# Values copied by tile into blocks, experts in two groups of tiles, weights spread through memory

## The edit

Values are computed by tiles (111 rows, 256 columns, in layer 2 with the 8 gate columns beside them), copied by ScalarE into `vrow`, whose zeros and ones are set once, and from there by one DMA for each image and parity into `vbd`. The combine weights of a group of tiles, (0, 1) or (2), are turned, stored to memory and read back spread over 128 partitions, in three parts. The experts run for group 0 and then for group 1, each with a bank of its own that is cleared by a product with zeros. Attended rows are turned by transposes and added by VectorE. The choice of the two gates moves from GpSimd to VectorE. Layer 1 projects queries and keys in two batches and layer 2 in three (before: three and two). The warm-up products have 400 columns instead of 512. ScalarE has one Exp at the start. The patch weights come in three parts. The calls are in a new order.

```diff
-BATCHES = (((0,), (1,), (2,)), ((0, 1), (2,)))
+BATCHES = (((0, 1), (2,)), ((0,), (1,), (2,)))
+GROUPS = ((0, 1), (2,))
+PARTS = ((0, 1), (1, 3), (3, 8))
-IDLE = 512
+IDLE = 400
...
+            def send_values(L, t):            # sync engine
+                sp.wait_ge(v_sb, 2 * (TILES * L + t + 1))
...
+                for i in range(IN_TILE[t]):
+                    for g in range(2):
+                        sp.dma_start(vbd[UPPER * g:UPPER * g + S, IMAGE0[t] + i, :, :, :],
+                                     vrow[S * i:S * (i + 1), t, g, :, :, :]).then_inc(in_v[t], 16)
+            def spread_weights(k):            # sync engine
+                n0, n1 = COLS[k]
+                sp.wait_ge(c_sb, GROUPS[k][-1] + 1)
+                sp.dma_start(kept[:, n0:n1], combT[0:E, n0:n1]).then_inc(in_kept[k], 16)
+                sp.wait_ge(in_kept[k], 16)
+                for q, (e0, e1) in enumerate(PARTS):
+                    sp.dma_start(cb[:, e0:e1, n0:n1], kept[e0:e1, n0:n1].partition_broadcast(P)).then_inc(in_cb[k][q], 16)
...
+            send_values(0, 0)
+            send_values(0, 1)
+            send_values(0, 2)
+            send_values(1, 0)
+            send_values(1, 1)
+            spread_weights(0)
+            send_values(1, 2)
+            spread_weights(1)
...
-            def values(L, p):                 # TensorE
-                for i in range(2):
-                    n0 = S * (2 * p + i)
-                    for c in range(DC):
-                        for g in range(2):
-                            last = pe.matmul(bank(b)[q0:q0 + S, i * P:(i + 1) * P], tT[L][:, c, n0:n0 + S],
-                                             w[:, c, 2 * D + P * g:2 * D + P * (g + 1)], start=(c == 0), stop=(c == DC - 1))
+            def values(L, t):
+                for c in range(DC):
+                    last = pe.matmul(bank(b)[0:m, 0:cols], tT[L][:, c, n0:n0 + m], w[:, c, 2 * D:2 * D + cols], start=(c == 0), stop=(c == DC - 1))
...
             def attend(L, p):
-                pe.wait_ge(v_sb, 2 * (pair_no(L, p) + 1))
+                for t in TILES_OF_PAIR[p]:
+                    pe.wait_ge(in_v[t], 16 * 2 * IN_TILE[t] * (L + 1))
...
-            def add_attended(p):              # TensorE, a product with a part of the identity
-            def gates(t):
-            def spread_weights(e):
-                pe.matmul(bank(SPREAD[e])[:, 0:NTOK], selw[:, e, :], combS[0:LO_ROW + E, :], start=True, stop=True).then_inc(sp_ps, 1)
+            def clear(k):
+                pe.matmul(bank(SUM[k])[:, 0:DC * (n1 - n0)], nought[:, 0:P], nought[:, 0:DC * (n1 - n0)], start=True, stop=True)
+            def experts(k, e):
+                pe.wait_ge(xw_made, E * k + e + 1)
                 for c in range(DC):
+                    to = bank(SUM[k])[:, c * (n1 - n0):(c + 1) * (n1 - n0)]
                     for i in range(DC):
-                        last = pe.matmul(bank(SUM[c])[:, 0:NTOK], we[:, i, e * D + c * P:e * D + (c + 1) * P], xw[:, e, i, :],
+                        last = pe.matmul(to, we[:, i, e * D + c * P:e * D + (c + 1) * P], xw[:, e, i, n0:n1],
...
+            def offsets(k):
+                for c in range(DC):
+                    pe.matmul(bank(SUM[k])[:, c * (n1 - n0):(c + 1) * (n1 - n0)], be[:, c * P:(c + 1) * P], combT[:, n0:n1],
...
             project(1)
-            turn_outputs(3)
-            gates(0)
             values(1, 0)
+            turn_outputs(0, 3)
+            queries(1, 0)
+            keys(1, 0)
             project(2)
             turn_tokens(1, 1)
...
-            def weighted(e):                  # VectorE
+            def weighted(k, e):
+                dve.wait_ge(in_cb[k][[q for q, (e0, e1) in enumerate(PARTS) if e0 <= e < e1][0]], 16)
+                dve.tensor_tensor(xw[:, e, :, n0:n1], tT[1][:, :, n0:n1], cb[:, e, n0:n1].unsqueeze(1).to_broadcast([P, DC, n1 - n0]),
...
+            def add_attended(p):
+                dve.wait_ge(a_ps, PAIRS + p + 1)
+                dve.tensor_tensor(to, src, to, ALU.add).then_inc(at_made, 1)
             def sum_out(t):
-                if t == 0:
-                    dve.wait_ge(ex_ps, DC * E)
+                dve.wait_ge(ex_ps, E * (k + 1))
+                dve.wait_ge(at_made, ADDED[t])
```

More of the change, by code:

```diff
@@ L43 @@
 BOTH = UPPER + S
+GAP0 = 32
 RG = 2
@@ L50 @@
 PAIRS_OF_TILE = ((0,), (1, 2), (2, 3))
-BATCHES = (((0,), (1,), (2,)), ((0, 1), (2,)))
+ADDED = tuple(ps[-1] + 1 for ps in PAIRS_OF_TILE)
+BATCHES = (((0, 1), (2,)), ((0,), (1,), (2,)))
 GAIN_ROW = 96
@@ L58 @@
 BANK = 512
-LO_ROW, AGAIN_ROW = 32, 64
-WROWS = AGAIN_ROW + E
-IDLE = 512
+GROUPS = ((0, 1), (2,))
+COLS = tuple((ROW0[ts[0]], ROW0[ts[-1] + 1]) for ts in GROUPS)
+PARTS = ((0, 1), (1, 3), (3, 8))
+IDLE = 400
 VW = HD + 1
-C_GO, C_BIAS, C_BV, C_KM, C_SIGN, C_WG, C_SEL, C_ID, C_END = np.cumsum([0, 2 * FC, 8, 2 * DC, HG, 1, DC * E, E, P]).tolist()
+C_GO, C_BIAS, C_BV, C_KM, C_SIGN, C_ID, C_END = np.cumsum([0, 2 * FC, 8, 2 * DC, HG, 1, P]).tolist()
 R_POS, R_ADD, R_G2, R_BO = range(4)
 SCORES, OUT, SUM = (0, 1), 2, (3, 4)
[L71 to L84, removed]
+PIXELS = ((0, 1), (5, 6), (1, 7))
+STAT = (1, 1, 1)
+EMBED = (0, 3, 0)
+OUTPUTS = ((3, 7, 6, 4), (7, 6, 5, 6))
+TURNED = ((4, 6, 4), (5, 4, 3))
+QUERIES = ((3, 3), (6, 5, 5))
+KEYS = ((7, 5), (5, 4, 6))
+VALUES = ((5, 6, 7), (3, 6, 6))
+PROBS = (((4, 6), (5, 7), (4, 6), (3, 4)), ((7, 4), (5, 7), (6, 5), (6, 5)))
+PROJECT = (5, 7, 7)
+WEIGHTS = (3, 7, 4)
+BACK = (7, 5, 7)
 def vit_layer(nc, a):
@@ L156, in vit_layer @@
         chosen = sb("chosen", [FULL, TILES, TOP + 1, E])
[L157 to L161, removed]
+        comb = sb("comb", [FULL, TILES, P])
+        nought = sb("nought", [P, DC * max(n1 - n0 for n0, n1 in COLS)], F32R)
+        combT = sb("combT", [P, NTOK])
+        cb = sb("cb", [P, E, NTOK])
         xw = sb("xw", [P, E, DC, NTOK])
@@ L172, in vit_layer @@
             sem, ("in_cst", "in_rows", "in_bo", "in_bp", "in_wa", "in_wo", "in_wb", "in_we", "in_be", "in_bg", "in_out"))
+        table_in = sem("table_in")
         in_x = [sem(f"in_x{t}") for t in range(TILES)]
[L174 to L178, removed]
+        in_v = [sem(f"in_v{t}") for t in range(TILES)]
+        in_cb = [[sem(f"in_cb{k}_{q}") for q in range(len(PARTS))] for k in range(len(GROUPS))]
+        in_kept = [sem(f"in_kept{k}") for k in range(len(GROUPS))]
+        in_wp = [sem(f"in_wp{k}") for k in range(3)]
+        idle_made, gaps_made, gains_made, mvx_zero, half_made, probs_zero, y_zero, comb_zero, nought_made, iota_made = map(
+            sem, ("idle_made", "gaps_made", "gains_made", "mvx_zero", "half_made", "probs_zero", "y_zero", "comb_zero", "nought_made",
+                  "iota_made"))
+        values_zero, gap_zero, ones_made = map(sem, ("values_zero", "gap_zero", "ones_made"))
         pix_ps, pixd_sb, pixa_sb, stat_made, mean_made, ve_made, dev_made, st_ps, st_sb, emb_ps, sums_sb, u_ps = map(
@@ L396, in queries_out, with values_out @@
                                    ).then_inc(q_sb, 1)
-            def values_out(L, p):
-                act.wait_ge(v_ps, pair_no(L, p) + 1)
-                if L == 0 and p == 0:
+            def values_out(L, t):
+                m = ROWS[t]
+                act.wait_ge(v_ps, TILES * L + t + 1)
+                if L == 1:
+                    act.wait_ge(lg_made, t + 1)
+                    act.wait_ge(in_v[t], 16 * 2 * IN_TILE[t])
+                if L == 0 and t == 0:
                     act.wait_ge(values_zero, 1)
-                if L == 1:
-                    act.wait_ge(o_ps, p + 1)
                 for g in range(2):
[L405 to L408, removed]
+                    act.activation(vrow[0:m, t, g, :, g, 0:HD], bank(VALUES[L][t])[0:m, P * g:P * (g + 1)].rearrange("p (k v) -> p k v", v=HD),
+                                   ACT.Copy).then_inc(v_sb, 1)
             def exps(L, p):
@@ L491, in _ @@
             gate_exps(0)
+            queries_out(1, 0)
             tokens_out(1, 1)
-            round_weights(0)
+            weights_out(0)
             gate_exps(1)
-            queries_out(1, 0)
-            weights_out(0)
+            values_out(1, 1)
+            queries_out(1, 1)
             tokens_out(1, 2)
-            values_out(1, 1)
-            round_weights(1)
-            queries_out(1, 1)
+            weights_out(1)
             exps(1, 0)
-            values_out(1, 2)
-            weights_out(1)
-            gate_exps(2)
+            queries_out(1, 2)
             probs_out(1, 0, 0)
@@ L533, in warm @@
                 for b in (*SCORES, OUT):
-                    pe.matmul(bank(b), idle[:, 0:P], idle[:, :], start=True, stop=True)
+                    pe.matmul(bank(b)[:, 0:IDLE], idle[:, 0:P], idle[:, :], start=True, stop=True)
                 pe.wait_ge(in_cst, 16)
@@ L564, in embed @@
                 for f in range(3 * k, 3 * k + 3):
+                    if t == 0 and f % 2 == 0:
+                        pe.wait_ge(in_wp[f // 2], 16)
```

(248 more changed lines are left out.)

168 lines of the change are left out of this document (63 added, 105 removed).

## The program it belongs to

```python
# 64 images, 36 patches + 1 class token = 37 tokens of D = 256, all float32
z = layernorm(patches) @ W_proj + b_proj;  z = layernorm(z)
h = concat([cls, z]) + pos_emb
# layer 1: attention of 16 heads of 16, then residual and normalisation
q, k, v = h @ Wq.T + bq, h @ Wk.T + bk, h @ Wv.T + bv
h = norm(h + (softmax(q k / 4) v) @ Wo.T + bo)
# layer 2: attention and a mixture of 8 experts, both on the same x = h
attn_out = softmax(q k / 4) v                       # q, k, v = x @ W_qkv + b_qkv
gate = softmax(x @ W_gate + b_gate)                 # 8 experts
combine = the two largest gates of a token at their places, else 0
moe_out = sum_e combine[:, e] * (x @ W_experts[e] + b_experts[e])
h = norm(h + attn_out + moe_out)
```

## Where the time went without the edit

| | |
|---|---|
| time, median of 3 | 99.41 us |
| the profiled execution's own time | 99.77 us |
| span of its slowest core | 97.0 us |
| TensorE busy | 84.6 us (87%) |
| its weight loads | 65.5 us |
| VectorE, ScalarE, GpSimd busy | 53.0, 30.9, 22.9 us |
| share of TensorE in the chain that ended last | 80% |

### Its profile

The page is one execution under the profiler, slowest core; times in us unless marked ns, Lnnn a source line. Parts: engine busy times, 40 slices in busy tenths (PEclk is TensorE's granted clock), DMA queues, the critical chain, the costliest instruction groups (busy, mean ns, idle before and its releaser), DMA issues.

```text
span 97.0 us, 2592 instructions; the slowest of 8 cores (94.4 to 97.1 us)
## 1 busy us (share of the span) xinstructions
PE 84.6 (87%) x868; PEld 65.5 (68%) x868; DVE 53.0 (55%) x129; ACT 30.9 (32%) x88; POOL 22.9 (24%) x53
## 2 busy tenths in 40 slices
PE   2996989999999999899599989999999999997400
PEld 2334766796797888677299779967778867874200
DVE  3071578428797377747648378767920592001860
ACT  0006251124355778534321778612123100000000
POOL 5983064821500000202641404000000000000360
PEclk9999999999999999999957999999999999999965
DMA  1999999996100000000000000000000000000013
GB/s 33 249 218 271 236 301 357 322 299 260 54 0 7 3 0 7 0 0 7 3 0 0 0 7 3 0 7 0 0 0 0 7 0 0 0 0 0 0 34 95
DMA packets 2449, 6.74 MB, mean 69 GB/s; under 512 B 381, under 2 KB 1254, under 8 KB 2310
## 3 DMA queue, kind: packets, MB, share of 16 engines
q1 hardware_dynamic: 2292, 6.50, 23.3%
q10 hardware_dynamic: 146, 0.09, 0.4%
HBM read 6.28 MB, written 0.31 MB: 68 GB/s over the span
## 4 chain that ended last, share of the span: by engine, by line
PE 80%; DVE 6%; issue 6%; POOL 2%; ACT 1%; POOLq 1%; DVEq 0%; ACTq 0%
PE ps L722 17%; PE ps L596 11%; PE ps L565 9%; PE ps L644 7%; PE ps L617 6%; PE ps L534 6%; PE ps L655 6%; PE ps L632 5%; PE ps L714 2%; PE ps L672 2%; PE ps L682 2%; PE ps L575 2%; PE ps L584 2%; POOL rstd L308 1%; PE ps L544 1%
## 5 line engine op out<-in xcount | busy, mean ns | idle before, releaser
L722 PE MATMUL ps<-xw,we 128*128 128x296 f32 x64 | 17.1, 418 | 0.0
L722 PEld LDWEIGHTS ps<-xw,we 128*128 128x128 f32 x64 | 11.8, 190 | 3.5 <-issue 0.2
L306 POOL TENSOR_SCALAR ve<-mv 111x1 f32<-111x1 f32 (+1 forms) x6 | 1.1, 191 | 50.0 <-DVE mv L1019 31.7
L565 PE MATMUL ps<-wp,xT 128*111 128x256 f32 (+1 forms) x36 | 8.8, 384 | 0.9 <-DVE xT L869 0.9
L420 ACT ACTIVATE pT<-ps 101x296 f32<-101x296 f32 x16 | 6.5, 415 | 9.2 <-PE ps L644 9.0
L928 DVE TENSOR_REDUCE mx<-ps 101x16 f32<-101x592 f32 x8 | 6.2, 773 | 5.0 <-PE ps L632 4.9
L916 DVE SCALAR_TENSOR_TENSOR kz<-ps,cst 128x444 f32<-128x444 f32 (+2 forms) x10 | 6.6, 705 | 3.1 <-PE ps L596 3.1
L644 PE MATMUL ps<-cst,prob 101*101 101x101 f32 x64 | 7.8, 260 | 0.0
L406 ACT ACTIVATE vbd<-ps 37x256 f32<-37x256 f32 x16 | 6.2, 386 | 4.5 <-PE ps L617 4.3
L565 PEld LDWEIGHTS ps<-wp,xT 128*111 128x111 f32 (+1 forms) x36 | 5.7, 172 | 2.5 <-issue 1.4
L644 PEld LDWEIGHTS ps<-cst,prob 101*101 101x101 f32 x64 | 6.7, 168 | 1.1 <-issue 0.4
(11 more groups left out here) (98 smaller groups left out, 124.8 us busy)
## 6 DMA issues: line engine op xcount, KB each, us to landing
we<-in_we SPq DMA_DIRECT2D x1, 2048.0 KB, 18.3
wp<-in_wp SPq DMA_DIRECT2D x2, 384.0 KB, 6.3
wa<-in_wa SPq DMA_DIRECT2D x1, 768.0 KB, 11.6
wb<-in_wb SPq DMA_DIRECT2D x1, 768.0 KB, 12.9
xr<-in_xr SPq DMA_DIRECT2D x2, 336.0 KB, 8.3
rows<-in_rows SPq DMA_DIRECT2D x1, 336.0 KB, 9.6
wa<-in_wa SPq DMA_DIRECT2D x1, 256.0 KB, 11.0
xr<-in_xr SPq DMA_DIRECT2D x1, 240.0 KB, 3.5
```

Of the source, the lines that this page charges most:

```text
L565: last = pe.matmul(bank(b)[0:XW[t], 0:D], xT[t][:, f, :], wp[:, f, :], start=(f == 0), stop=(f == FC - 1))
L722: last = pe.matmul(bank(SUM[c])[:, 0:NTOK], we[:, i, e * D + c * P:e * D + (c + 1) * P], xw[:, e, i, :], start=False, stop=(e == E - 1 and ...
```

## Forecast, written ahead of the run

TensorE was taken to set the pace, busy 84.6 of 97.0 us. Work -3.4, start -1.2, end -2.1, between layers -1.5 and new waits +1.4 summed to -6.8 us, giving 92.6 us, range 89.3 to 97.0.

## Measured

Slower: a run takes 34.6% more time than it did.

The changed kernel takes 134.17 us, the median of 10 runs (133.37 to 135.53), against 99.81 us of the kernel before on the same chip: ratio 1.346, 95% interval 1.339 to 1.353. I had forecast 92.6 us. TensorE's busy time hardly changed, 84.6 to 87.7 us; its span grew from 97.0 to 133.0 us.

The account below looks back on a forecast made before the run.

Parts of the forecast that it names:

- slack in front of both first uses: Values pass through a DMA before attending in both layers; claimed slack before each first use, with no time charged.
- new waits: Before the first expert: weights stored to memory and read back, two landings of about 2 us each; charged +1.4 us.
- The strongest case against: Both layers: landings and small transfers 4 to 5 us late, clock halved behind gaps; 100.8 us; slower by over 1%: 0.08.
- The weights' trip: Combine weights go to memory and back before the first expert, which TensorE reaches about 5 us earlier; charged 1.4 us.
- Between the layers: TensorE stood still nearly 4 us, then its clock fell to 0.72; tile 0's queries and keys fill part: -1.5 us.
- TensorE's work: Values by tiles, no spreading products, attended rows by transposes, against costlier offsets, clearing and experts: net -3.4 us.
- The experts: Experts run by groups of 185 and 111 columns: 2.25 instead of 2.01 us each, +1.9 us over eight.
- The end: From last expert to last normalised tile: 5.7 us for three tiles, about 3.5 with one tile left: -2.1 us.
- The start: Warm-up products of 400 columns instead of 512 save 1.2 us if pixels have landed.

## Afterwards

### Why the prediction was wrong

**The cause.** The kernel went from 99.8 to 134.2 us because the values now pass through 32 small copies of 37 partitions each, and such a copy moves at about the rate of one DMA engine out of sixteen: 24 GB/s, 1.7 us for 40 KB, with a DMA share of 0.06 to 0.08. With 48 partitions in each copy, and nothing else changed, the kernel took 98.6 us; with 47 it took 148.3 (one run). The shape of the copies is thus worth 35.6 us, as much as the whole loss of 34.4. Where the spread weights were read from an input in the first load phase instead of going through memory, the same change of shape was worth 20.0 us (118.7, one run, against 98.7): a part of the price is what the copies do to the trip of the weights behind them.

**How the copies cost that much.** TensorE stood idle for 12.4 us of the span before and for 45.3 after. It waited 13.9 us for layer 1's copies, whose train of sixteen lasted from 21.8 to 52.0 us, then 11.8 us for the first expert's input, which waited for the first trip of the weights, and 9.2 us for a softmax that VectorE began only behind its wait for the second. The store of the combine weights, issued behind copies, needed 7.57 us; with copies of 48 partitions in front it needed 1.52. VectorE waited for each of the two trips of the weights, 26.1 us together, since the call that begins the second stood in its order behind the call that waited for the first. And TensorE's granted clock fell behind its idle stretches (0.79, 0.67 and 0.50 of full in three of them), so its busy time did not sink with the work: 87.7 us, against 80.7 with 48 partitions.

**The step that failed.** The prediction put the copies of the values at nothing: they "now pass through a DMA before attending, and there is slack in front of both first uses". No duration of a copy and no number of copies stands in its sum; its 1.4 us for new waits are argued from the two landings of the weights, taken at about 2 us each from the last store of the result. In layer 1 the sixteen copies took 30.2 us, and TensorE waited 13.9 us for them. The store that served as the measure has 80 or 112 partitions, both multiples of 16; the copies have 37. The number of copies was in the diff, and there was a hint: the kernel before rounds its pixel loads and its stores up to a multiple of 16 partitions. The page of the Trainium skill on DMA, "DMA: Bandwidth & Descriptors", section "Why a DMA increments its semaphore by 16 and not by 1", states that a copy runs on the largest number of engines, up to 16, that divides the slowest dimension of both of its sides. The measured shares agree with it.

**The strongest case against** named the right place, late landings and a clock that halves behind each gap, at 100.8 us. Its size was 4 to 5 us of lateness at each layer; TensorE waited 13.9 us in layer 1, up to 7.7 at once, and 11.8 and 9.2 us behind the two trips of the weights in layer 2.

**The weights' trip** was charged with 1.4 us. With copies of 48 partitions, and the spread weights read from an input in mid-kernel instead, the kernel took 92.6 us and not 98.6: the trip costs 5.3 to 6.1 us even when the queue in front of it is short. On the slowest core 3.5 us are TensorE's wait before the first expert and 1.8 us two experts at half clock (4.33 us instead of 2.53); together 5.3, and the spans of the slowest cores, 96.4 and 91.0 us, differ by 5.4. Two landings of about 2 us were forecast; there they took 1.5 and 6.7 us. On four of the eight cores TensorE waited 0.5 us or not at all, as the first read landed within 3.3 us. So the forecast was near for those and missed for the slowest, which sets the time; what makes the landings differ stays open.

**Between the layers** 1.5 us were forecast to be won, from TensorE having "stood still for nearly 4 us" there. The chain leaves TensorE for 3.9 us, but it had other work meanwhile; its own waits were 0.65 and 0.71 us. The dearer part was the clock: sixteen products of 185 columns took 4.29 us there, and 2.69 at full clock in the kernel of 92.6 us. Three lines of the kernel before, then one of that kernel:

```profile
47.04 0.38 PE L584 MATMUL ps<-cst,tok 111*128 111x111 f32 x2 [0.65 <-DVE tok L961]
48.12 0.53 PE L690 MATMUL ps<-cst,tT 128*111 128x8 f32 x4 [0.71 <-ACT tT L384]
48.65 4.29 PE ps L596 x16
...
22.73 2.69 PE ps L598 x16
```

In the kernel of 92.6 us the waits between the layers are 0.15 and 0.30 us and the clock does not fall, some 2.5 us won. Against that, TensorE's waits from 31 to 43 us, in layer 1's attention, went from 0.6 to 2.3 us, a term that the forecast did not have.

**What held.** TensorE's work was forecast to fall by 3.4 us. In the kernel of 92.6 us it was busy 78.8 instead of 84.6 us; of this difference 1.1 is the shorter warm-up, 1.6 the clock between the layers, and 1.7 went the other way in the first embedding, which leaves an estimate of 4.8. The experts, forecast at +1.9 us by splitting their columns, went from 17.1 to 18.9 us busy, and from 16.6 to 17.5 on the chain. The end, forecast to shrink from 5.7 to about 3.5 us, took 3.8. So without slow copies and without the trip most of the forecast gain was there. That the time was exactly the 92.6 us of the forecast is luck: that kernel does not compute its weights' spread, it did not pay the charge of 1.4 us, and it saved more of TensorE's work than forecast, which stands against the new waits in layer 1 and the next point.

**The start** was forecast at -1.2 us for a shorter warm-up. Put back to 512 columns in the kernel of 92.6 us, it gave 92.0. On its slowest core the shorter warm-up ended 0.9 us earlier, and the first embedding then took 4.6 us instead of 2.8, as on one other core of the eight; the metric is the slowest core. The difference in time is small beside its interval; the durations in the traces are not.

### What to carry to other kernels

Before pricing a copy, look at the number of partitions on both sides: copies of 37 and 47 partitions went at 24 and 25 GB/s and held up all that stood behind them, while copies of 48 landed in 2.0 us. Padding with harmless rows was then cheaper than exactness. Read the DMA line of the page together with the GB/s line: here a share of 0.06 to 0.08 with a steady 24 GB/s was about one engine at work, though the digits say 0. When transfers enter a path, count what stands behind them on the same queue and what stands behind their waiter on its engine; here a store of 5.8 KB and a whole second trip paid for the copies' shape. And look at every core before calling a landing cheap or dear: the same small read took 3 us on one and 6.7 on another, and the time is that of the slowest.

### What the hardware showed that was not expected

- One partition less (48 to 47) took the kernel from 98.6 to 148.3 us, and the median issue of a copy from 0.592 to 2.016 us: the issuing queue is held back by the slow copies, so later issues pay as well.
- Reading a few experts' rows of 740 or 444 bytes back into all 128 partitions took 5.4 to 6.9 us to land in the changed kernel, even for the smallest part of 55.5 KB (5.4 us). With copies of 48 partitions the first part, 92.5 KB, landed in 2.9 to 6.7 us on the eight cores of one execution, and the store before it in 1.5 to 1.6 us.
- Where TensorE had been idle for some microseconds (0.96 us of work in 4.5) the granted clock fell to half, 1.2 of 2.4 GHz, and stayed there after work had come back: sixteen records took 4.33 us instead of 2.53.
